# A graph network on one core: the typed attention's first pass rearranged, and the relational values gathered beside earlier loops into device memory

**Trace summary.** How to read it: one execution, slowest core, us unless ns; L and a number is a source line. 1 busy time by engine, 2 the same in 40 slices (tenths; PEclk the granted TensorE clock), 3 DMA queues, 4 the chain that set the end, 5 groups by cost and what they waited for, 6 DMA issues and landing times. The chain is left out here.

```text
span 5570.1 us, 81908 instructions
## 1 busy us (share of the span) xinstructions
PE 3508.8 (63%) x19282; PEld 3012.5 (54%) x19283; DVE 2833.7 (51%) x8668; ACT 775.1 (14%) x1756; POOL 2989.3 (54%) x2911
## 2 busy tenths in 40 slices
PE   0000599867777577847645444568887999556665
PEld 0000488856666466735624433357676898246663
DVE  5100388854444344444796443357666555344443
ACT  1000022221111111112100000211111000312222
POOL 3777577736777377720035776058887000047772
PEclk9999998975555555557555555765555555789998
DMA  5233455533223122224502333244444333012222
GB/s 206 73 77 79 111 156 150 149 64 86 76 75 72 53 76 76 77 33 135 120 15 61 78 79 62 70 140 128 125 126 119 98 112 85 6 53 62 63 62 34
DMA packets 538364, 490.42 MB, mean 88 GB/s; under 512 B 229590, under 2 KB 443800, under 8 KB 538264
## 3 DMA queue, kind: packets, MB, share of 16 engines
q0 software_dynamic: 99328, 211.51, 16.0%
q1 hardware_dynamic: 369048, 202.79, 13.1%
q10 hardware_dynamic: 69888, 75.00, 5.1%
HBM read 366.59 MB, written 122.43 MB: 88 GB/s over the span
## 5 line engine op out<-in xcount | busy, mean ns | idle before, releaser
L625 POOL DMA_INDIRECT ring<-table_gine,idx x1248 | 1243.4, 996 | 574.6 <-issue 363.7
L1569 PE MATMUL ps<-msg,oh 128*128 128x128 f32 (+1 forms) x3328 | 680.0, 369 | 280.8 <-DVE HA L671 275.9
L625 POOL DMA_INDIRECT ring<-table_msg,idx x416 | 421.9, 1014 | 756.6 <-SPq L187 630.1
L1569 PEld LDWEIGHTS ps<-msg,oh 128*128 128x128 f32 x3328 | 592.0, 267 | 358.4 <-DVE HA L671 306.2
L655 POOL DMA_INDIRECT arena<-table_keys_values,idx x416 | 511.3, 1229 | 331.5 <-SPq L187 205.1
L671 DVE TENSOR_TENSOR mraw<-ps,ring 128x512 f32<-128x512 f32 x416 | 287.0, 690 | 789.1 <-DMA ring<-table_gine,idx 506.7
L1578 PE MATMUL ps<-wt,ear 64*128 64x128 f32 x2496 | 568.7, 396 | 43.0 <-DMA ear<-edge_attr_T 43.0
L671 DVE TENSOR_TENSOR HA<-HA,ps 128x128 f32 (+1 forms) x1664 | 475.8, 286 | 170.3 <-DVE HA L671 150.4
L1578 PEld LDWEIGHTS ps<-wt,ear 64*128 64x128 f32 x2496 | 486.4, 288 | 104.4 <-issue 92.7
L611 POOL DMA_INDIRECT slot_records<-arena,slotr x400 | 393.4, 983 | 200.4 <-issue 121.2
L671 DVE TENSOR_TENSOR oh<-iota_n,dl 128x512 f32<-128x512 f32 x624 | 429.1, 688 | 48.0 <-DVE small L671 27.6
(11 more groups left out here) (297 smaller groups left out, 6429.5 us busy)
## 6 DMA issues: line engine op xcount, KB each, us to landing
ear<-edge_attr_T SPq DMA_DIRECT2D x312, 128.0 KB
oh<-slot_rows ACTq DMA_DIRECT2D x104, 256.0 KB, 4.5
ear<-slot_rows ACTq DMA_DIRECT2D x208, 128.0 KB, 2.9
slot_values<-arena SPq DMA_DIRECT2D x104, 256.0 KB, 3.3
ring<-slot_values SPq DMA_DIRECT2D x104, 256.0 KB, 3.1
slot_records<-msg SPq DMA_DIRECT2D x32, 650.0 KB, 11.1
arena<-slot_records SPq DMA_DIRECT2D x104, 200.0 KB
edge_attr_T<-arena ACTq DMA_DIRECT2D x104, 192.0 KB
```

Source lines behind the costliest of these rows:

```text
L625: pool.indirect_dma_start(out=ring[:, k % 4, j, 0:width], out_offset=None, in_=table[:, :], in_offset=bass.IndirectOffsetOnAxis(ap=idx[:, ...
L1569: ins = M.matmul(out_of(t, j), oh[:, t.s4, j, :], x, start=True, stop=True)
```

**Timings so far.**

| | us |
|---|---|
| median of 3 executions | 5562.72 (5556.96 to 5578.97) |
| the profiled execution, its own time | 5571.87 |
| its span in the trace | 5570.1 |
| PE busy / DVE busy / POOL busy / ACT busy | 3508.8 / 2833.7 / 2989.3 / 775.1 |
| mean granted TensorE clock | 0.689 of full |

**Task.**

```python
def relational(h, src, tgt, edge_type, WQ, WK, WV, a_vec):        # L1: 5 relations, 50000 edges, 3125 nodes
    a_q, a_k = a_vec[:128], a_vec[128:]
    h_prime = 0
    for r in range(5):
        Qn, Kn, Vn = h @ WQ[r], h @ WK[r], h @ WV[r]
        e = leaky(Qn[tgt] @ a_q + Kn[src] @ a_k, 0.2)
        e_m = where(edge_type == r, e, -1e30)
        e_max = segment_max(e_m, tgt)
        e_exp = exp(e_m - e_max[tgt])
        attn = e_exp / (segment_sum(e_exp, tgt)[tgt] + 1e-10)
        h_prime += segment_sum(where(edge_type == r, Vn[src] * attn, 0), tgt)
    return elu(h_prime)

def typed(x, src, dst, edge_type, node_type, ...):               # L2: 8 heads of 16
    Q, K, V = per node type: x @ W_Q[t], x @ W_K[t], x @ W_V[t]   # block diagonal over the heads
    kt = K[src] @ W_edge[edge_type]
    scores = (Q[dst] * kt).sum(-1) / sqrt(16) * mu[:, edge_type].T
    smax = segment_max(scores, dst)                              # first pass
    ex = exp(scores - smax[dst])                                 # second pass
    den = segment_sum(ex, dst)
    agg = segment_sum(V[src] * (ex / (den[dst] + 1e-10)), dst)
    h = layer_norm(x + agg @ W_out + b_out)
    return layer_norm(h + gelu(h @ W1 + b1) @ W2 + b2)

# each layer: h = relu(layernorm(x)); x = x + layer(h)
# L0 (three GINE rounds), L1 relational, L2 typed, L3 message passing
```

**Modification.** Relational layer: GpSimd starts all 416 value gathers as soon as the table is written, into a buffer of 12 batches; SyncE writes each gathered batch to device memory (256 KB), and the attention loop's four-batch ring is filled from there by one DMA per batch, two batches after the loop's front. The loads of three of the four block-diagonal weights of the typed layer are issued before the relational layer ends instead of behind it.

Typed layer, first pass: the transposed one-hot of the destinations is no longer made by an f32 one-hot, four transposes and a copy, but compared directly in bf16 against destination rows read from device memory. The query rows are looked up as three bf16 parts (12 matmuls a batch instead of 4 in f32), with the split made once per block beside the query products. The resets of the running maximum are computed once, at the start of the second GINE round, kept in device memory and read back per batch; the maximum is taken straight from PSUM, and the choice of each segment's last edge sits in a one-hot whose index column (`dl_end`) is -1 elsewhere.

```diff
-PRE = 12
+DEEP = 12
+        resets = dram("reset_rows", [NT, NHEAD, P])
-        vpre = HA[:, 0:PRE * B * D].rearrange("p (k j d) -> p k j d", k=PRE, j=B)
+        vdeep = HA[:, 0:DEEP * B * D].rearrange("p (k j d) -> p k j d", k=DEEP, j=B)
-        ohx = T[0][:, 0:2 * B * P].rearrange("p (h b d) -> p h b d", h=2, b=B)
+        flat_ring, flat_msg = (v[:, :, :, :].rearrange("p a b d -> p (a b d)") for v in (ring, msg))
+        QB = [v[:, 0:NPAD // 2].bitcast(BF16).rearrange("p (b d) -> p b d", b=NBLK) for v in (flat_ring, flat_msg, AG)]
+        q_rest = mraw[:, :, :, :].rearrange("p a b d -> p (a b d)")[:, 0:5 * D].rearrange("p (b d) -> p b d", b=5)
+        NED = T[2][0:GT, 0:NG4 * (P + 1)].rearrange("p (g s) -> p g s", g=NG4)
+        RSD = T[2][0:GT, 1024:1024 + NG4 * P].rearrange("p (g s) -> p g s", g=NG4)
@@ sync engine (SP) @@
+                    sp.wait_ge(dve_made, ends_set)
+                    for g in range(NG4):
+                        sp.dma_start(resets[g * GT:(g + 1) * GT], RSD[:, g, :].unsqueeze(1).to_broadcast([GT, NHEAD, P])).then_inc(rowsd_out, 16)
...
-            join.to("tr_clear")
-
+            for k in range(NB):
+                sp.wait_ge(qa.gath[k % 4], 16 * B * (k // 4 + 1))
+                if k >= 4:
+                    sp.wait_ge(rel_out[k % 4], 16 * (k // 4))
+                sp.dma_start(vals[k], vdeep[:, k % DEEP].rearrange("p j d -> p (j d)")).then_inc(rel_out[k % 4], 16)
+            sp.wait_ge(dve_made, gm_set)
             for h in range(NHEAD):
                 s = slice(h * HD, (h + 1) * HD)
                 load(WQV[s, :, h * HD:(h + 1) * HD], a["L2_gnn_W_Q"][:, h].rearrange("t d f -> d t f"))
                 load(WQV[s, :, D + h * HD:D + (h + 1) * HD], a["L2_gnn_W_V"][:, h].rearrange("t d f -> d t f"))
                 load(WKb[s, :, s], a["L2_gnn_W_K"][:, h].rearrange("t d f -> d t f"))
+            join.to("tr_clear")
+            for h in range(NHEAD):
...
+            def resets_of(k):
+                if k >= 4:
+                    sp.wait_ge(qm["scanned"], k - 3)
+                sp.dma_start(rz[:, k % 4], resets[k * B:(k + 1) * B].rearrange("t h s -> (t h) s")).then_inc(resets_in[k % 4], 16)
+            for k in range(4):
+                resets_of(k)
             for k in range(NB):
+                if k >= 8:
+                    resets_of(k - 4)
                 sp.wait_ge(qm.gath[k % 4], 16 * B * (k // 4 + 1))
                 sp.wait_ge(values_out[k % 4], 16 * (k // 4))
                 sp.dma_start(vals[k].rearrange("p (j d) -> p j d", j=B), kvring[:, k % 4, :, D:2 * D]).then_inc(values_out[k % 4], 16)
+            for k in range(NB - 4, NB):
+                resets_of(k)
@@ gpsimd (POOL): gathers of the relational values @@
-            pool.wait_ge(dve_made, sc_set)
             for k in range(NB):
-                if k == 8:
-                    pool.wait_ge(qs2["copied"], NB)
-                if k >= PRE + 4:
-                    pool.wait_ge(qa["sums"], k - 3)
+                if k >= 4:
+                    pool.wait_ge(qa.gath[k % 4], 16 * B * (k // 4))
+                if k >= DEEP:
+                    pool.wait_ge(rel_out[k % 4], 16 * ((k - DEEP) // 4 + 1))
                 for j in range(B):
-                    row = bass.IndirectOffsetOnAxis(ap=idx5[:, k * B + j:k * B + j + 1], axis=0)
-                    if k < PRE:
-                        pool.indirect_dma_start(out=vpre[:, k, j, :], out_offset=None, in_=tab1[:, :],
-                                                in_offset=row).then_inc(first_values, 16)
-                    else:
-                        pool.indirect_dma_start(out=ring[:, k % 4, j, 0:D], out_offset=None, in_=tab1[:, :],
-                                                in_offset=row).then_inc(qa.gath[k % 4], 16)
+                    pool.indirect_dma_start(
+                        out=vdeep[:, k % DEEP, j, :], out_offset=None, in_=tab1[:, :],
+                        in_offset=bass.IndirectOffsetOnAxis(ap=idx5[:, k * B + j:k * B + j + 1], axis=0)).then_inc(qa.gath[k % 4], 16)
@@ vector (DVE) @@
+                ch(V.memset(NED, 1.0))
+                ch(tt(NED[:, :, 1:P], row16[:, 1, :, 1:P], row16[:, 1, :, 0:P - 1], ALU.not_equal))
+                ch(V.tensor_scalar(RSD, NED[:, :, 0:P], -4 * BIG, None, ALU.mult))
+                ch(V.tensor_scalar(dl_end[:, :], dl[:, :], 1.0, None, ALU.add))
+                dve.wait_ge(pe_made, ends_turned)
+                ch(tt(dl_end[:, :], dl_end[:, :], ps[:, 4, 0:NT], ALU.mult))
+                ch(V.tensor_scalar(dl_end[:, :], dl_end[:, :], -1.0, None, ALU.add))
...
-            ch_scan, ch_acc = Steps(dve, qm["ch_scan"], 4), Steps(dve, qm["ch_acc"], 2)
-
-            def scan_max(n):
-                def body(t):
-
-                    ch_scan.start(t.n)
-                    rows = B * n
-                    z, key = tz[0:rows, t.h, 0:P], tz[0:rows, t.h, P:2 * P]
-                    reset, f, start = sf[0:rows, t.h, 0:P], sf[0:rows, t.h, P:2 * P], ne[0:rows, t.h, :]
-                    dve.wait_ge(qm["rows_sb"], t.n + 1)
-                    if t.late(2):
-                        dve.wait_ge(qm["back"], t.n - 1)
-                    ch_scan.step(tt(start[:, 1:P], key[:, 1:P], key[:, 0:P - 1], ALU.not_equal))
-                    yield
-                    ch_scan.done()
-                    ch_scan.step(V.tensor_scalar(reset, start[:, 0:P], -4 * BIG, None, ALU.mult))
-                    yield
-                    ch_scan.done()
-                    ch_scan.step(V.tensor_tensor_scan(f, reset, z, 0.0, ALU.add, ALU.max))
-                    yield
-                    ch_scan.done()
-                    ch_scan.step(tt(f, f, start[:, 1:P + 1], ALU.mult))
-                    yield
-                    ch_scan.done()
-                    dve.sem_inc(qm["scanned"], 1)
-                return body
+            ch_acc = Steps(dve, qm["ch_acc"], 2)
+
+            def scan_max(t):
+
+                dve.wait_ge(qm["rows"], t.n + 1)
+                dve.wait_ge(resets_in[t.s4], t.u * 16 + 16)
+                if t.late(2):
+                    dve.wait_ge(qm["back"], t.n - 1)
+                V.tensor_tensor_scan(sf[:, t.h, :], rz[:, t.s4, :], ps[0:B * NHEAD, 4 + t.h, 0:P], 0.0, ALU.add, ALU.max).then_inc(qm["scanned"], 1)
+
+            def end_onehots(t):
+                if t.late(4):
+                    dve.wait_ge(qm["sums"], t.n - 3)
+                tt(oh[:, t.s4], iota_n[:, :].unsqueeze(1).to_broadcast([P, B, P]),
+                   dl_end[:, bass.ds(t.k * B, B)].unsqueeze(2).to_broadcast([P, B, P]), ALU.is_equal).then_inc(qm["onehot"], 1)
+
+            def max_dst_onehots(t):
+                t2 = Batch(t.r, t.s, 1)
+                dve.wait_ge(drin[t.s4], t2.u * 16 + 16)
+                if t.late(2):
+                    dve.wait_ge(qm["node"], t.n - 1)
+                V.tensor_scalar(oT[:, t.h, 0], drow[:, t.s4], iota_p, None, ALU.is_equal).then_inc(qm["onehotT"], 1)
...
+            join.to("tr_keysT")
+            for b0 in range(0, NBLK, 5):
+                dve.wait_ge(pn_free, QV_EVACS + b0 + 5)
+                split([v[:, b0:b0 + 5, :] for v in QB], Qn[:, b0:b0 + 5, :], q_rest)
...
-            ch_tr = Steps(dve, trs_sem, 4)
+            ch_tr = Steps(dve, trs_sem, 3)
             def tr_score(t):
                 ch_tr.start(t.k)
                 s = small3[:, t.s4, 0:B * NHEAD]
                 if t.late(4):
                     dve.wait_ge(qm["rows"], t.n - 3)
-                ch_tr.step(V.tensor_scalar(small3[:, t.s4, 32:64].rearrange("p (j g) -> p j g", j=B),
-                                      dl[:, bass.ds(t.k * B, B)].unsqueeze(2).to_broadcast([P, B, NHEAD]), 0.0, None, ALU.add))
-                yield
-                ch_tr.done()
...
-            run(dve, [(11, acc_max(NHEAD)), (4, tr_score), (7, scan_max(NHEAD)), (7, onehots(qm["onehot"], qm["sums"], oh)),
-                      (0, onehots(onehot_tr, qm["turned"], ohx, lambda t: t.k))])
+            run(dve, [(9, acc_max(NHEAD)), (3, tr_score), (5, scan_max), (6, end_onehots), (1, max_dst_onehots)])
@@ scalar (ACT) @@
+            def rel_values_back(t):
+                act.wait_ge(rel_out[t.s4], t.u * 16 + 16)
+                if t.late(4):
+                    act.wait_ge(qa["sums"], t.n - 3)
+                act.dma_start(ring[:, t.s4, :, 0:D], vals[bass.ds(t.k, 1)].rearrange("a p (j d) -> p (a j) d", j=B)).then_inc(rel_in[t.s4], 16)
+            run(act, [(4, att_exp), (0, att_in), (2, rel_values_back)])
...
-            def score_rows(n):
-                def body(t):
-                    act.wait_ge(qm["rows"], t.n + 1)
-                    if t.late(2):
-                        act.wait_ge(qm["scanned"], t.n - 1)
-                    A.activation(tz[0:B * n, t.h, :], ps[0:B * n, 4 + t.h, 0:2 * P], ACT.Copy).then_inc(qm["rows_sb"], 1)
...
-                o = 128 * t.h
-                A.activation(gm[:, t.s4, :, 0:NHEAD], ps[:, 6, o:o + B * NHEAD].rearrange("p (j g) -> p j g", j=B), ACT.Copy)
```

(130 more changed lines are left out.)

2 lines of the change are left out of this document (removed).

**Estimate beforehand.** GpSimd's gathers, not arithmetic, were taken to pace the attention loop and typed first pass. Savings 190 - 30 + 90 + 11 - 13 = about 248 us gave 5562.7 - 248 = 5315 us, 8 in 10 between 5260 and 5385.

**After the run.** Run time went down by 3.3%.

| | before | after |
|---|---|---|
| median us | 5560.15 (4 runs, 5556.96 to 5578.97) | 5379.32 (4 runs, 5373.16 to 5390.43) |
| ratio, 95% interval | | 0.967 [0.9643, 0.9697] |
| span of the profiled execution | 5570.1 | 5377.7 |
| mean granted TensorE clock | 0.689 | 0.684 |

The kernel is 181 us faster (5560.15 - 5379.32). Each boundary is the first or last instruction of a kind in the trace. A difference of a few us in one stage is not to be trusted: the part ahead of the lookup loop took between 2558.0 and 2580.6 us in the eight traces of this document.

A forecast was written before the change was run, and what follows sets the result against it.

The forecast's parts named there:

- The gathers pace the attention loop, and will not when they are ahead.: Relational attention loop: TensorE waits 2.9 of 5.12 us a batch for gathers; early start has 260 to 300 done beforehand.
- Then the loop runs at 2.9 us a batch, 300 us.: Relational attention loop: runs on its engines, 104 x 2.9 = about 300 us instead of 494, saving about 190.
- the read back: Beside the attention loop: reading the gathered values back costs 10 us.
- The lookup loop loses 20 us to the shared DMA engines.: Lookup loop: row loads, keeping DMA engines 0.63 busy, share them with gathers and 256 KB writes; 20 us lost.
- First pass from 6.2 to 5.3 us a batch, 90 us, by the gathers' spacing and not by TensorE.: Typed first pass: removing one of two one-hots that stretch gathers saves 90 us; lighter TensorE work is hidden.
- The small terms: Earlier weight loads save 11 us; the query split costs 3, extra rows and writes before the second GINE round about 10.
- the extra rows ahead of the second GINE round: Ahead of the second GINE round: the extra rows and their writes cost about 10 us.
- DMA engines saturate, and the kernel ends slower.: Lookup loop doubles to 360 us, attention stays 5 us a batch, first pass gains half: about 5690 us; slower 0.02.

**Why the prediction held, and where its sum was off.**

The forecast was 5315 us, 5260 to 5385, and clearly faster; measured were 5379.32 us. The direction and the main mechanism held, and the time lies near the upper end of the range: the gain was 181 us instead of 248.

**The main cause.** Two loops were paced by GpSimd's issue of gathers, one indirect DMA per tile, and the change takes that pace off one and quickens it in the other. The relational part alone, added to the kernel before, gave 124 us (5442.12 against 5565.86 us for the kernel before, measured beside it). Its attention loop went from 468 to 347 us in the traces. Before, GpSimd had stood idle for 84 and 40 us, until the segment loop was done and until the ring had free slots, and then issued the remaining 352 gathers at 1.25 us each, 5.0 us a batch, with the loop behind it; through the deep buffer and device memory it goes on without stopping, and about 290 of the 416 are done by 2975 us, ahead of the loop. The lookup loop gave 26 us back. The other 63 us (5442.12 - 5379.32) are mostly the quicker first pass: with a second f32 one-hot per batch put back into it the kernel took 5430.41 us, 51 more.

**"The gathers pace the attention loop, and will not when they are ahead."** Right. Before, TensorE waited 2.7 to 3.0 us for a gather in each batch of 5.0; after, its sums waited for none. The forecast counted 260 to 300 gathers done at 2975 us; at its own lower bound of 1.25 us a gather the count would have been 320. In the trace it was about 290.

**"Then the loop runs at 2.9 us a batch, 300 us."** This is the term that was mis-sized, and the largest error. From the first lookup to the closing zero products (the stretch of 494 us that the forecast started from) the traces have 494.0 us before and 354.5 after, a saving of 140 us, where 190 less 10 for the read back were forecast. From first to last lookup the loop took 348 us, 3.4 a batch. Three terms were missing or too small.
- The 2.9 us a batch hold for ten batches that the program writes out with constant waits (TensorE's sums of the kernel before, 2990.30 to 3019.24 us). Where the hardware loop began, in the same trace and with the values lying ready or nearly so, the starts were 3.0 us apart, with 0.6 to 0.8 us of idle time ahead of them instead of 0.4:

```profile
3022.75 2.07 PE L1714 MATMUL ps<-ring,oh 128*128 128x128 f32 x8 [0.73 <-issue]
...
3025.78 2.07 PE L1714 MATMUL ps<-ring,oh 128*128 128x128 f32 x8 [0.61 <-issue]
...
3028.80 2.07 PE L1714 MATMUL ps<-ring,oh 128*128 128x128 f32 x8 [0.63 <-issue]
...
3031.75 2.07 PE L1714 MATMUL ps<-ring,oh 128*128 128x128 f32 x8 [0.78 <-DMA ring<-table_rel,idx]
```

  Over 90 batches that is some 10 us, an estimate from three intervals.
- The read back of 256 KB a batch, for which the forecast had 10 us: with a quarter of it the loop took 330.5 us, so three quarters of it cost 18 us.
- The gathers and their writes beside it: behind their end the loop made 59 batches between 3150 and 3340 us, 3.2 us each; beside them 20 batches in 70 us, 3.5 each. Over the some 38 batches beside them that is about 11 us. With the gathers started only at the scores, so that they ran beside all of the loop, it took 376 us.

These make about 40 of the 48 us above 300, with some overlap; the rest stays open. The time of one batch is not explained to the end either: VectorE waits 0.75 us a batch for the load of the destination rows. A first explanation, that this load came too late only because it stood behind the exponential in ScalarE's queue, was wrong: with the two exchanged the kernel took 5375.24 us and the loop 347.1.

**"The lookup loop loses 20 us to the shared DMA engines."** Right: 26 us; DMA share 0.85 instead of 0.63, row loads landing in 5.7 instead of 4.5 us. But the early start bought nothing: with the gathers started at the scores, as before, the kernel took 5379.46 us.

**"First pass from 6.2 to 5.3 us a batch, 90 us, by the gathers' spacing and not by TensorE."** Right in size and in place: 5.4 us a batch, 80 us, and GpSimd waited for no other engine in the stretch looked at, before or after. But the step read the gain from the one f32 one-hot that goes, and left out that the bf16 comparison that comes in holds gathers too. Before, a gather of 0.95 us that met VectorE's pair of one-hots ended 0.86 us after the pair did; in the changed kernel the gathers that meet the one-hot and the bf16 comparison end 0.81 to 0.84 us after the latter. The comparisons run 1.27 us together before and 0.92 after. Put back, the second one-hot cost 51 us; the other 30 fit the change in where the gathers begin beside the comparisons, which is argued from their lengths and not tested. The Trainium skill, "SBUF — State Buffer", section "SBUF: two separate sides", says that VectorE and GpSimd share a pair of SBUF ports under "an exclusive lock, not a bandwidth split", for VectorE instructions in a 2-port mode or, only against a GpSimd instruction that reads SBUF, with two SBUF inputs. The trace agrees for the f32 one-hots, whose two inputs lie in SBUF, with gathers of up to 2.3 us beside the pair; and with one put back, a gather of 1.80 us was held through the bf16 comparison as well. It shows no such hold for short steps with two inputs in SBUF: with four short steps a batch added, the longest gather that met one of the three of about 32x128 and neither a one-hot nor the bf16 comparison took 1.04 us.

**The small terms.** The forecast had 10 us for the extra rows ahead of the second GINE round. The part ahead of the lookup loop took 2558.0 and 2565.7 us in the two traces without them and 2561.6 to 2580.6 in the six with them, so a price between 0 and some 15 us can't be told from noise. From the start of the closing zero products to the first pass's first gather 12 us were saved, not 8, and 5 of them because the zero products took 6.3 instead of 11.0 us, at a granted clock of 0.88 instead of 0.50. The segment loop and the stages behind the first pass lost 11 us that the forecast did not have.

By the stages of the two traces the saving is 140 - 26 + 80 + 12 - 2 - 11 = 193 us in rounded terms (the spans differ by 192), against 180 - 20 + 90 + 8 - 10 = 248 in the forecast. 40 us of the difference lie in the attention loop.

**"DMA engines saturate, and the kernel ends slower."** Did not happen: 0.85 busy in the lookup loop, 0.78 in the attention loop beside the gathers, at the price above.

**What to carry to other kernels.**

- Where indirect gathers pace a loop, ask first who holds back their issue. Here GpSimd stood idle for 84 us until another loop was done and for 40 us until slots came free, and then could not catch up. A deep buffer with a way out that does not depend on the loop's consumer took 120 us off a loop of 468, even at the cost of one more write and read of all the data; starting the gathers earlier as well only moved the contention.
- Beside gathers, look at which VectorE instructions hold them, and not at VectorE's busy share: one f32 comparison of 0.67 us with both inputs in SBUF cost about 0.5 us a batch of a loop in which VectorE was idle for a third of the time, while a reduction of 0.69 us held none of the 55 gathers that met it and no one-hot.
- A pace read from the unrolled head of a loop can be too good for its body: 2.9 us a batch in the head here, 3.0 where the hardware loop began. Read it behind that point.

**What was not expected of the hardware.**

- Four short VectorE steps with operands in SBUF (0.2 to 0.3 us each) hardly lengthened the gathers beside them: mean 1.15 us with them, 1.17 without, and 1.04 us for the longest gather that met one of the three of about 32x128 and neither a one-hot nor the bf16 comparison.
- A bf16 comparison of 0.33 us, with a scalar per partition as its second operand, holds gathers like the f32 one-hot of 0.67 us: the gathers longer than 1.0 us in the changed kernel's first pass all ended 0.81 to 0.84 us behind the end of the two.
- TensorE stood idle for 0.6 to 0.8 us before a batch's sums in the hardware loop and for about 0.4 in the unrolled batches. Waits and block numbers are computed in registers in the loop and are constants ahead of it; that this is the reason is likely, but no run tested it.
- The first pass got a lower granted clock with less TensorE work: 0.58 with 117.56 us busy of 140, 0.50 with 100.79. It held nothing up there that shows: GpSimd, which sets the pace, waited for no other engine.
